# In each attention step of a two-layer decoder, the products that take the maximum away move in front of the mask

### What does this kernel compute?

```python
scores = jnp.einsum('bqhd,bkhd->bhqk', Q, K)
scores = jnp.where(causal[None, None], scores, -jnp.inf)
attn = jax.nn.softmax(scores.astype(jnp.float32), axis=-1).astype(X.dtype)
out = jnp.einsum('bhqk,bkhd->bqhd', attn, V).reshape(B, S, D)
return out @ Wo.T + bo
```

### Which lines change?

In TensorE's attention loop `less_max` of unit t-2 is issued first, then `mask` and `scores` of unit t, then `scores_by_key` of unit t-2.

```diff
                 for t in steps(run, 12):
+                    older, of = unit_at(run, t, 2)
+                    if older:
+                        less_max(older, of)
                     c, u = unit_at(run, t, 0)
                     if c:
                         mask(c, u)
                         scores(c, u)
-                    c, u = unit_at(run, t, 2)
-                    if c:
-                        less_max(c, u)
-                        scores_by_key(c, u)
+                    if older:
+                        scores_by_key(older, of)
```

### What does the profiler show before the change?

How to read it: one execution, slowest core, us unless ns; L and a number is a source line. 1 busy time by engine, 2 the same in 40 slices (tenths; PEclk the granted TensorE clock), 3 DMA queues, 4 the chain that set the end, 5 groups by cost and what they waited for, 6 DMA issues and landing times. The chain is left out here.

```text
span 602.5 us, 12935 instructions
## 1 busy us (share of the span) xinstructions
PE 560.4 (93%) x4865; PEld 343.4 (57%) x4865; DVE 363.9 (60%) x793; ACT 258.8 (43%) x529; POOL 306.1 (51%) x384
## 2 busy tenths in 40 slices
PE   5989997999699999999998799989999997999998
PEld 3545665444446666664665456655555554465587
DVE  5346764899836545452486667776577754872241
ACT  1215453000475666552445245645465553204440
POOL 3418762888765445330034478869799962300000
PEclk8899999999879999998999879999999997999999
DMA  6897009000006333321305991011120031017311
GB/s 216 140 116 287 3 15 414 19 0 0 1 2 189 113 106 102 101 100 45 106 14 69 121 266 46 4 26 35 37 82 2 2 120 41 0 52 299 126 42 62
DMA packets 25133, 53.04 MB, mean 88 GB/s; under 512 B 3515, under 2 KB 16333, under 8 KB 23153
## 3 DMA queue, kind: packets, MB, share of 16 engines
q1 hardware_dynamic: 24357, 51.01, 31.2%
q10 hardware_dynamic: 716, 1.21, 0.6%
HBM read 41.51 MB, written 1.12 MB: 71 GB/s over the span
## 5 line engine op out<-in xcount | busy, mean ns | idle before, releaser
L1314 PE MATMUL PS<-R 128*128 128x256 f16 (+5 forms) x1864 | 203.1, 277 | 2.3 <-DVE R L1178 1.4
L1314 PEld LDWEIGHTS PS<-R 128*128 128x128 f16 (+4 forms) x1864 | 127.7, 104 | 79.3 <-issue 47.7
L796 ACT ACTIVATE R<-PS 128x512 f32<-128x512 f32 x128 | 69.4, 594 | 88.9 <-PE PS L1314 88.8
L1093 DVE TENSOR_REDUCE mx<-PS 128x4 bf16<-128x512 f32 x128 | 82.3, 685 | 34.9 <-PE PS L1314 27.1
L591 POOL TENSOR_TENSOR R<-mx,causal 128x512 bf16<-128x512 bf16 x64 | 66.8, 1064 | 44.1 <-DVE mx L1093 29.8
L1314 PE MATMUL PS<-xnT,R 128*128 128x512 f16 (+1 forms) x348 | 87.1, 392 | 2.1 <-ACT xnT L710 2.1
L591 POOL TENSOR_TENSOR R<-mx,R 128x512 bf16<-128x512 bf16 x64 | 65.4, 1042 | 10.6 <-PE PS L1314 7.0
L1169 DVE TENSOR_TENSOR R<-R,wr 128x512 f32<-128x512 f32 (+1 forms) x46 | 33.8, 734 | 58.9 <-ACT R L874 53.8
L874 ACT ACTIVATE R<-PS,small 128x512 f32<-128x512 f32 (+1 forms) x50 | 34.3, 685 | 51.0 <-PE PS L1314 51.0
L1314 PEld LDWEIGHTS PS<-xnT,R 128*128 128x128 f16 (+1 forms) x348 | 34.6, 101 | 36.6 <-issue 4.7
L539 POOL TENSOR_SCALAR veps<-mv 128x1 f32<-128x1 f32 (+1 forms) x30 | 7.1, 237 | 70.1 <-DVE mv L958 70.0
(11 more groups left out here) (205 smaller groups left out, 797.8 us busy)
## 6 DMA issues: line engine op xcount, KB each, us to landing
R<-in_experts_dram SPq DMA_DIRECT2D x5, 1536.0 KB, 8.3
R<-R SPq DMA_DIRECT2D x48, 128.0 KB, 6.3
wr<-g_scr SPq DMA_DIRECT2D x16, 256.0 KB, 3.3
R<-in_w_dram SPq DMA_DIRECT2D x1, 3200.0 KB, 18.4
R<-in_w_dram SPq DMA_DIRECT2D x1, 3168.0 KB, 11.1
WT<-in_wt_a_dram SPq DMA_DIRECT2D x2, 1024.0 KB, 12.3
R<-in_toe_dram SPq DMA_DIRECT2D x1, 2048.0 KB, 11.4
wr<-g_scr SPq DMA_DIRECT2D x10, 192.0 KB, 2.8
```

The lines of the kernel that those rows point to most:

```text
L796: s.activation(PTm[:, n % 4, 4 * k:4 * k + 4, :], bank(2 + (2 * n + k) % 3).rearrange("p (h q) -> p h q", h=4), ACT.Exp, scale=c["sc"]).th ...
L1093: v.tensor_reduce(mx[:, n % 4, 4 * k:4 * k + 4], bank(k).rearrange("p (h k) -> p h k", h=4), AX.X, ALU.max).then_inc(S("att_mx"), 1)
L1314: return nc.tensor.matmul(o_, l, r, start=start, stop=stop)
```

### How long did it take before?

| | |
|---|---|
| time, median of 3 runs | 599.25 us (597.21 to 602.25) |
| span of the profiled execution | 602.5 us |
| TensorE matmul busy, share of the span | 560.4 us, 93% |
| TensorE weight load busy | 343.4 us, 57% |
| VectorE busy | 363.9 us, 60% |
| GpSimd busy | 306.1 us, 51% |
| ScalarE busy | 258.8 us, 43% |
| maximum's products (`negidb`) | 512 matmuls, 224 ns mean each |

### Faster or slower?

Faster: a run takes 1.4% less time than it did.

The changed kernel took 590.08 us (median of 5 runs, 589.22 to 593.29) against 599.25 us before: a ratio of 0.9857, 95% interval 0.9818 to 0.9896. In a later set the same two kernels gave 592.93 against 599.49 us, 0.9890 (0.9839 to 0.9941). The change is worth a little over 1%, 6.6 to 9.2 us, in the predicted range and near the predicted 592.5 us. A ratio leaves out executions over 1.5% above the fastest of their kernel, so it can differ from the ratio of the medians.

A forecast was written before the change was run, and what follows sets the result against it. TensorE was taken to bound these stages: 12.8 us saved, less 2.4 us in steps at VectorE's pace, leaves 10.4; less a third for waits, about 7 us, so 592.5 us, range 586 to 601.

The forecast's parts named there:

- The price of a change: TensorE's attention steps: weight loads pause 0.10 us at each change of row layout; two fewer save 0.20 us a step.
- The discount for waits: A third off the remaining 10.4 us: maximum's products, asked for 0.85 us earlier, need GpSimd's unit and ScalarE's exponentials.
- the other side of the forecast: GpSimd's late product delays next maxima in the second run, 0.3 us in 48 steps: about 602 us; slower by over 1%: 0.10.
- The steps that wait for VectorE: Second attention run: 12 loads wait for maxima, 4.5 us together; their gain, 2.4 us, goes into a longer wait.
- 12.8 us of savings: All 64 attention steps on TensorE: two layout changes fewer, 0.20 us a step, before any waits are taken off.

### Why was the prediction right?

**The main cause.** TensorE alternates between products on all 128 rows (mask, maximum) and products on 24 or 48 rows (scores, products by key). The new order joins each kind, which leaves two such changes a step in place of four, and in cross attention it lets the products by key run beside the scores. Moving one of the eight maximum's products back between scores and products by key, with no instruction added, gave 603.42 us, 1.0003 of the kernel before (0.9958 to 1.0047), and so undid the whole gain of 1.1 to 1.4%. Executions of one kernel differ with TensorE's mean granted clock. On each kernel's own line against it, at 0.975, called equal clock below, this kernel is at 599.8 us, the kernel before at 598.2 and the changed one at 590.3 and 590.1 in two sets.

**The price of a change, 0.20 us for two a step: right.** It was read from two pauses of 0.10 us in the weight loads. In the first attention's full steps the period of two steps fell from 6.26 us to 5.83, so 0.215 us a step; nothing there was lost to waits. Each pair of lines is the start and the end of such a period, in the kernel before and then in the changed one:

```profile
62.96 0.59 PE L1314 MATMUL PS<-causal,identb 128*128 128x512 bf16 x2
...
69.22 0.59 PE L1314 MATMUL PS<-causal,identb 128*128 128x512 bf16 x2
```

```profile
57.69 0.61 PE L1314 MATMUL PS<-negidb,R 128*128 128x128 bf16 x8
...
63.52 0.61 PE L1314 MATMUL PS<-negidb,R 128*128 128x128 bf16 x8
```

By the Trainium skill, TensorEngine Tiling, Key Properties, a change of the tiling mode drains TensorE while a change of tile does not. The traces agree in that the loads pause at each change of layout, for 0.10 us, which the page does not give, and not among sixteen products that go back and forth between rows 0 and 64.

**Cross attention was sized too low, and its waits too.** The prediction counted 0.20 us a step everywhere. In cross attention scores and products by key together went from 0.65 to 0.34 us and the maximum's products from 0.55 to 0.46: 0.40 us a step. The surplus is that scores of one unit and products by key of another lie on different row groups and run at the same time. With both put on the same rows the pair took 0.54 us. By the Trainium skill, TensorEngine Tiling, Key Properties, different tiles can load and multiply in parallel; this is the trace's case of it. Against it the waits were larger than forecast: four units took 10.90 us before and 10.04 after, which is 0.215 us a unit, about half of the 0.40:

```profile
434.71 0.61 PE L1314 MATMUL PS<-R,identb 128*128 128x512 bf16 x2
...
445.61 0.61 PE L1314 MATMUL PS<-R,identb 128*128 128x512 bf16 x2
```

```profile
426.70 0.62 PE L1314 MATMUL PS<-negidb,R 128*128 128x128 bf16 x8
...
436.74 0.62 PE L1314 MATMUL PS<-negidb,R 128*128 128x128 bf16 x8
```

The halving is not spread evenly. From scores to scores the four steps took 2.10, 3.00, 3.06 and 2.74 us before and 2.11, 2.96, 2.64 and 2.33 after: two saved 0.4 us each, and two nothing. Two errors of opposite sign left the sum close, and that part of the hit is luck.

**The discount for waits: right in kind, and GpSimd was named as the one to watch.** The loads that had never waited for GpSimd's mask less maximum wait 5.0 us for it in cross attention, where GpSimd is busy for 79.6 of 86.5 us. It did not become the strong loss that the other side of the forecast described: the wait came in 11 places, and it stayed under the saving.

**The steps that wait for VectorE gave nothing: right, but they are more than counted.** The prediction took the 12 loads that waited for the maxima as 12 such steps, 2.4 us. In a short step of cross attention, one without products with the values, scores follow scores after 2.10 us before and 2.11 us after, and in the step behind it the mask now waits for the maxima (0.77 us from its start to the scores, where it took 0.52). So half of the steps in this pattern gave nothing. The count of the loads waiting for the maxima stayed at 12.

**The sum.** 12.8 us of savings less waits was put at 7, and at equal clock the gain is 7.9 to 8.1 us. In the traces the first attention gave 2.9 us, the second self attention 0.9 and cross attention 4.9, 8.7 in all. By count of steps the self attentions should have given 6.4 us; their first steps follow VectorE's maxima (2.18 us a step before and after) and gave none. In the second one full steps save as in the first where nothing else waits: two took 6.26 us before and 5.83 after. The next two took 6.59 us before and 6.84 after, because the transposes of the next layer's rows then waited for GpSimd's splitting subtraction, which they had not done before:

```profile
367.76 0.38 PE L1337 MATMUL PS<-identh,R 128*128 128x128 f16 x4 [0.62 <-POOL R L562]
...
374.32 0.39 PE L1337 MATMUL PS<-identh,R 128*128 128x128 f16 x4 [0.35 <-POOL R L562]
```

This wait, 1.0 us in two places, is one that the prediction did not name. With the new order in the self attentions alone the kernel was 3.5 us faster at equal clock, with it in cross attention alone 4.7.

**What the prediction did not see is that the place matters as well as the grouping.** Mask, maximum's products, scores, products by key has the same changes of layout, and measured 598.80 us, 0.9984 (0.9948 to 1.0020), or 595.2 us at equal clock: 3 of the 8 us. Part of it is a loop that the prediction never drew: scores, maxima on VectorE, mask, next scores. With the maximum's products behind the mask they stand in that loop, and a short step took 2.55 us in place of 2.11. In front of the mask they fill the time in which TensorE waits for the maxima anyway. Early position without the grouping is worth nothing: maximum's products and products by key both in front of the mask measured 598.58 us. Using mask first only where the step before had products with the values gave 592.61 us, but at equal clock still some 3 us more than the changed order, so part of this cost is open.

### What carries over to other kernels?

Look at the weight loads for pauses between groups that use different numbers of rows, and count them per loop: here each costs 0.10 us. Ordering a step so that equal layouts stand together saved 0.2 us of a 3 us step, and 0.4 us where groups on disjoint rows came to stand side by side, without touching an instruction. Steps whose pace another engine set gave nothing. Then check what the order puts inside the loop that another engine paces; work belongs before the product that waits, not between it and the one that the other engine waits for. When savings of 1% are compared, look at the mean granted clock of each execution first.

### What did the runs show of the hardware that was not expected?

- Products of different size and unit on different rows overlap almost fully: in cross attention two of 24 rows by 512 columns added 0.01 us to eight of 24 rows by 128 columns (0.34 against 0.33 us), but 0.21 us when they shared rows.
- A single full-row product between two groups of part rows costs more than its own pass: from the scores' start to the group behind the products by key it went from 0.34 to 0.81 us, while the maximum's group in front became 0.07 us shorter (0.39 in place of 0.46).
- The spread between executions of one kernel goes with the granted clock: for 67 executions of the kernel before 5.3 us per 0.01 of its mean. In the profile of the order mask, maximum's products, scores, products by key TensorE ran at 1.2 GHz from 45 to 50 us, behind a stretch in which it stood idle between products for the maxima:

```profile
39.00:45.00 6.00, 3.34 (x31) 1.51 (x30) 3.00 (x5) 0.00 (x0) 3.38 (x4) 0.97 1.16 118
45.00:50.00 5.00, 4.20 (x44) 2.58 (x42) 1.97 (x4) 1.41 (x3) 2.73 (x3) 0.50 1.06 289
```

The last column but two is the clock: 0.97, then 0.50.
